# Inverse query and key norms of a cross attention: from GpSimd powers to ScalarE logarithm and exponential

### Which function is being tuned?

```
def rmsnorm(x, g, eps=1e-5):
    return x * rsqrt(mean(square(x), -1) + eps) * g
q = (layernorm(x) @ Wq).reshape(B, 32, 16, 128)
k = (ctx @ Wk).reshape(B, 257, 16, 128)
v = (ctx @ Wv).reshape(B, 257, 16, 128)
q, k = rmsnorm(q, gq), rmsnorm(k, gk)
scores = einsum('bqhd,bkhd->bhqk', q, k) / sqrt(128)
out = einsum('bhqk,bkhd->bqhd', softmax(scores), v)
x = x + out.reshape(B, 32, 2048) @ Wo
```

### What was edited?

The addition of epsilon and the power leave GpSimd. ScalarE makes `exp(-0.5 * ln(sum + eps))` in two instructions: for the queries on 128x16 values (twice), for the keys on 128x32 values (once for each of the 8 batch elements, both row halves together, where GpSimd worked on 128x16 twice). ScalarE does this two entries of the plan after the last product concerned. GpSimd keeps the splits and the multiplication of the queries; from the third batch element of the attention on, its split of the last probabilities comes before its split of the key norms. The norms of the last context row stay on GpSimd. One table set that has both logarithm and exponential is loaded by hand at the start, and the Silu table by hand in the second layer, right after the last use of Exp there.

```
-    SPLIT_ROW, SPLIT_LAST, KEY_NORM = 9, 5, 9
+    SPLIT_ROW, SPLIT_LAST, KEY_NORM = 9, 5, 7
 ...
+            def inverse_norms(g):
+                act.wait_ge(s_red, wide_use[("q", g, 1)] + 1)
+                wait(act, s_qn, g)
+                if g == 0:
+                    act.wait_ge(s_sel, 5)
+                act.activation(rq[:, :], ssq[:, :], ACT.Ln, bias=norm_eps[:, 0:1]).then_inc(s_rq, 1)
+                act.wait_ge(s_rq, 2 * g + 1)
+                act.activation(rq[:, :], rq[:, :], ACT.Exp, scale=-0.5).then_inc(s_rq, 1)
+
+            def inverse_key_norms(b):
+                two = slice(2 * b, 2 * b + 2)
+                act.wait_ge(s_red, wide_use[("k", b, 3)] + 1)
+                act.activation(rk[:, two, :], ssk[:, two, :], ACT.Ln, bias=norm_eps[:, 0:1]).then_inc(s_rk, 1)
+                act.wait_ge(s_rk, KEY_NORM * b + 1)
+                act.activation(rk[:, two, :], rk[:, two, :], ACT.Exp, scale=-0.5).then_inc(s_rk, 1)
+
+            act.preload_act_table_set("natural_log_exp_and_others")
             for q, (s, uses, product) in enumerate(plan):
                 if before(q):
                     square(before(q))
+                if q > 1 and before(q - 1) and before(q - 1)[0] == "q" and before(q - 1)[2] == 1:
+                    inverse_norms(before(q - 1)[1])
+                if q > 1 and before(q - 1) and before(q - 1)[0] == "k" and before(q - 1)[2] == Q4 - 1:
+                    inverse_key_norms(before(q - 1)[1])
 ...
             def query_norms(g):
-                pool.wait_ge(s_red, wide_use[("q", g, 1)] + 1)
-                pool.tensor_tensor(rq[:, :], ssq[:, :], norm_eps[:, 0:H], ALU.add).then_inc(s_rq, 1)
-                pool.wait_ge(s_rq, 2 * g + 1)
-                pool.tensor_tensor(rq[:, :], rq[:, :], minus_half[:, 0:H], ALU.pow).then_inc(s_rq, 1)
                 pool.wait_ge(s_rq, 2 * g + 2)
 ...
-            def inverse_norms(b, i):
-
-                at, n = 2 * b + i, KEY_NORM * b + 2 * i
-                pool.wait_ge(s_red, wide_use[("k", b, 2 * i + 1)] + 1)
-                pool.tensor_tensor(rk[:, at, :], ssk[:, at, :], norm_eps[:, 0:H], ALU.add).then_inc(s_rk, 1)
-                pool.wait_ge(s_rk, n + 1)
-                pool.tensor_tensor(rk[:, at, :], rk[:, at, :], minus_half[:, 0:H], ALU.pow).then_inc(s_rk, 1)
-                pool.wait_ge(s_rk, n + 2)
-
             def key_norms(b):
                 two = slice(2 * b, 2 * b + 2)
-                split_parts(pool, s_rk, KEY_NORM * b + 4, rk[:, two, :], zeros[:, :].rearrange("p (a h) -> p a h", h=H),
+                pool.wait_ge(s_rk, KEY_NORM * b + 2)
+                split_parts(pool, s_rk, KEY_NORM * b + 2, rk[:, two, :], zeros[:, :].rearrange("p (a h) -> p a h", h=H),
                             [rk3[:, two, i, 0:H] for i in range(3)], [resid[:, i, two, :] for i in range(2)])
 ...
             for n in range(B + LAG + 1):
                 a = n - LAG
-                if 1 <= n <= B:
-                    inverse_norms(n - 1, 1)
+                if 1 <= n <= B and a < 1:
                     key_norms(n - 1)
                 if n == 1:
                     query_norms(0)
 ...
                 if 1 <= a < B:
                     split_last(a - 1, a - 1, slice(0, Q4))
+                if n <= B and a >= 1:
+                    key_norms(n - 1)
 ...
                 if n == 3:
                     query_norms(1)
-                if n < B:
-                    inverse_norms(n, 0)
 ...
             last_taps(1, 1)
+            act.preload_act_table(ACT.Silu)
```

### What did one profiled run look like?

One profiled execution on the slowest core, in us unless ns is written; L12 is line 12 of the kernel. 1 busy time (PEld: TensorE's weight loads), 2 busy tenths in 40 slices (PEclk: granted clock), 3 DMA queues, 4 the chain that ended last, 5 costly groups with the idle time before them and its releaser, 6 DMA issues. The chain is left out here.

```text
span 377.1 us, 7845 instructions; the slowest of 8 cores (369.8 to 377.1 us)
## 1 busy us (share of the span) xinstructions
PE 315.9 (84%) x2993; PEld 204.8 (54%) x2994; DVE 242.2 (64%) x594; ACT 194.3 (52%) x389; POOL 206.3 (55%) x288
## 2 busy tenths in 40 slices
PE   0899797998999997999988879999897767499555
PEld 0334574454564544656866657776675653378322
DVE  0555217286856679660279787999789797046875
ACT  1246556385787795353049664875274440133052
POOL 6486999678996766732118464678715000257301
PEclk9999999899999999999999698999999999579965
DMA  7999910060000000500003990211220012000000
GB/s 118 309 324 288 212 52 1 0 238 1 0 2 0 0 4 0 222 0 2 0 3 80 272 356 10 59 30 33 45 70 3 0 41 59 16 2 3 0 3 28
DMA packets 21582, 27.20 MB, mean 72 GB/s; under 512 B 10152, under 2 KB 18600, under 8 KB 19880
## 3 DMA queue, kind: packets, MB, share of 16 engines
q1 hardware_dynamic: 21016, 26.63, 24.3%
q10 hardware_dynamic: 528, 0.07, 0.1%
HBM read 24.64 MB, written 2.03 MB: 71 GB/s over the span
## 5 line engine op out<-in xcount | busy, mean ns | idle before, releaser
L433 PE MATMUL xa_wide<-xa_wk,xa_ctxT 128*128 128x512 f32 x128 | 63.3, 622 | 11.3 <-DMA xa_wk<-in_L_xattn_Wk 11.0
L523 ACT ACTIVATE xa_sq<-xa_wide 128x1024 f32<-128x1024 f32 (+1 forms) x38 | 38.8, 1023 | 31.3 <-PE xa_wide L433 29.8
L718 POOL TENSOR_TENSOR xa_rk<-xa_rk,top_minus_half 128x16 f32<-128x16 f32 x16 | 47.2, 2951 | 1.3
L568 DVE TENSOR_REDUCE xa_ssk<-xa_sq 128x8 f32<-128x1024 f32 x32 | 38.7, 1212 | 7.5 <-ACT xa_sq L523 7.4
L433 PEld LDWEIGHTS xa_wide<-xa_wk,xa_ctxT 128*128 128x128 f32 x128 | 22.9, 196 | 31.3 <-issue 29.7
L1202 PE MATMUL da_banks<-da_xnT,da_wvg 128*128 128x256 f32 x128 | 30.5, 385 | 8.1 <-ACT dw_wq L1464 6.1
L1162 POOL TENSOR_TENSOR da_pairs<-da_pairs,dw_wq 128x512 f32<-128x512 f32 x8 | 10.2, 1272 | 45.3 <-ACT da_pairs L1472 45.3
L1202 PEld LDWEIGHTS da_banks<-da_xnT,da_wvg 128*128 128x128 f32 x128 | 23.3, 190 | 13.1 <-ACT dw_wq L1464 5.8
L600 DVE CUSTOM_DVE_ANT_0 xa_ssb<-xa_scores,xa_rkb 128x257 f32<-128x257 f32 x32 | 13.6, 424 | 21.5 <-issue 15.0
L1014 POOL TENSOR_TENSOR da_kq<-da_kq,da_shifted 128x496 f32<-128x496 f32 x14 | 17.5, 1248 | 16.4 <-DVE da_kq L1512 16.4
L1006 POOL TENSOR_TENSOR da_pairs<-da_prod 128x256 f32<-128x256 f32 x32 | 22.8, 730 | 6.6 <-DVE da_prod L1534 6.2
(11 more groups left out here) (276 smaller groups left out, 709.4 us busy)
## 6 DMA issues: line engine op xcount, KB each, us to landing
dw_wk<-in_L_xattn_Wq SPq DMA_DIRECT2D x1, 2048.0 KB, 14.5
xa_wo<-in_L_xattn_Wo SPq DMA_DIRECT2D x1, 2048.0 KB, 21.0
dw_wq<-in_L_attn_Wq SPq DMA_DIRECT2D x1, 2048.0 KB, 11.3
dw_wk<-in_L_attn_Wk SPq DMA_DIRECT2D x1, 2048.0 KB, 8.5
da_wo<-in_L_attn_Wo SPq DMA_DIRECT2D x1, 2048.0 KB, 12.4
da_wvg<-in_L_attn_Wv SPq DMA_DIRECT2D x1, 2048.0 KB, 18.3
da_wvg<-in_L_attn_Wg SPq DMA_DIRECT2D x1, 2048.0 KB, 21.0
dw_wk<-in_L_ffn_w_T SPq DMA_DIRECT2D x2, 704.0 KB, 6.5
```

Source lines behind the costliest of these rows:

```text
L433: mm = pe.matmul(out, ctxT[:, use[1], i * P:(i + 1) * P], wk[:, cols], start=True, stop=True)
L523: act.activation(sq[0:rows, n % 2, :], values, ACT.Square).then_inc(s_sq, 1)
L568: dve.tensor_reduce(dst[:, 8 * half:8 * half + 8], sq[0:rows, n % 2, :].rearrange("p (h d) -> p h d", d=DH), AX.X, ALU.add).then_inc(s_red, 1)
L718: pool.tensor_tensor(rk[:, at, :], rk[:, at, :], minus_half[:, 0:H], ALU.pow).then_inc(s_rk, 1)
```

### How long did it take before?

| what | value |
|---|---|
| time, median of 3 runs | 378.85 us (376.27 to 381.57) |
| time of the profiled execution | 378.86 us |
| its span, slowest core (core 2) | 377.1 us |
| spans of the 8 cores | 369.8 to 377.1 us |
| mean granted TensorE clock, core 2 | 0.945 |
| busy, whole span: PE / DVE / ACT / POOL | 315.9 / 242.2 / 194.3 / 206.3 us |
| busy, 40 to 60 us: PE / DVE / ACT / POOL | 17.72 / 3.77 / 11.30 / 18.59 us |
| busy, 120 to 140 us: PE / DVE / ACT / POOL | 19.83 / 14.21 / 16.33 / 11.67 us |
| key powers (L718), 16 of them | 47.2 us of POOL, 2951 ns each |

### Did it help?

The kernel now needs 0.87% less time.

The kernel after took 375.08 us (median of 15 runs, 374.13 to 377.42), the kernel before in the same series 378.85 us. The ratio is 0.9913, 95% interval 0.9892 to 0.9933: about 3.3 us faster by the ratio.

What follows compares the result with a forecast made beforehand. TensorE was taken to set the pace in the first 180 us, with gains only where it waits for GpSimd. 378.85 - 5.5 (three places, clock included) + 1.2 (ScalarE) = 374.5 us, range 369.5 to 379.0.

Steps and rivals of the forecast that it cites:

- two waits of TensorE at the start of the attention: TensorE's waits for GpSimd, 1.88 us for normalised queries and 1.90 us for the second batch element's split norms, both go.
- The clock behind the second wait: Four products after the split-norms wait at 64.66 us take 1.88 us in place of 2.82: 0.9 us back.
- The third place: TensorE's waits for the split of the last probabilities, 0.58 us at 144 us and about 0.2 at 159 us, go.
- ScalarE's price: Twenty added ScalarE instructions, about 0.6 us for each of 10 calls; 1.2 us of the 6 charged as lost time.
- The way to a slower kernel: All 10 ScalarE calls fall on the path at about 0.8 us, swallowing early gains: about 383 us; no separate chance given.

### Why was the prediction right, and which of its terms were not?

The prediction was 374.5 us (range 369.5 to 379.0), no change beyond 2% as the likeliest; 375.08 us was measured, ratio 0.9913. The direction and the size held, but that the time came within 0.6 us of the forecast is in part luck: a price for ScalarE that was not paid (1.2 us) and a clock term counted too low stood against a term of 0.8 us that brought nothing and two losses that were not foreseen.

**The main cause: two waits of TensorE at the start of the attention.** The prediction said that most of the 53 us of GpSimd's powers runs beside TensorE, and that the gain lies in a few places; the two large ones are TensorE's wait of 1.88 us for the first normalised query tile and of 1.90 us for the second batch element's split norms. Both went, on all eight cores, and the cause of the shorter time is that, with the clock that no longer falls behind the second. Counted from TensorE's first key product behind the first query products, the second of these places comes 3.57 us earlier; 0.2 us of the 3.78 went into a handoff with ScalarE (0.29 us) that TensorE now meets. That these two places are the cause is shown by a kernel that moves to ScalarE only the two calls which feed them: GpSimd stays busy for 196.4 of its 206.3 us, and the stage (from that same mark to TensorE's last output product) still falls from 151.8 to 148.2 us, compared on cores where the clock did not fall. Moving the key norms alone, 16 of 18 powers, gave a ratio of only 0.9965; moving the query norms alone, 2 of 18, gave 0.9929. The intervals of these two overlap, but the spans of cores 4 to 7 tell them apart (372.0 and 370.9 us, standard errors 0.2). GpSimd's total load does not explain that order.

**The clock behind the second wait: counted 0.9 us, measured 1.7 us on five of eight cores.** The prediction had read only the four products behind the wait (2.82 us in place of 1.88). The query products behind them also ran at the lower level: from the second norms to the third the kernel before took 19.1 us on the cores where the clock fell and 17.4 us on the others, and 17.4 us everywhere after the change. The Trainium skill (TensorE: Matmul & The Clock Gate, What's actually happening) says that the array's clock follows recent activity and that where the change falls varies from run to run; by that rule such a wait can cost more than itself, and not on every core, and the trace agrees.

**The third place: counted 0.8 us, brought none.** The waits for the split of the last probabilities (0.58 us near 140 us, 0.2 near 159) did go. But TensorE then waits for VectorE's copy a few microseconds later, behind a rounding of the feed-forward weights, and that wait grew from 1.91 to 2.51 us: the 0.6 us went straight into it. This is the step that failed: a wait was taken out of the sum without a look at what ends the next one.

**Not foreseen: the clock fell behind that longer wait, on all eight cores.** It cost about 1.7 us: the stretch from the output products behind that wait to the next transposed norms takes 11.98 us, and 10.29 us in the same kernel with two of VectorE's roundings of the feed-forward weights put one attention quarter later. So what the change won back in clock at 62 us it lost at 144 us. With the roundings out of the way the wait was 0.78 us, the clock stayed up, and the kernel reached 0.984 of the time before. The fall is not certain after such a wait: with only the key norms moved it came on two of eight cores behind the same 2.51 us. A further loss of 0.3 us was not foreseen either: near 82 us GpSimd's multiplication of the second query tile now holds up VectorE for 2.17 us in place of 1.46, and TensorE's wait for VectorE there grew from 0.95 to 1.28 us. That link is read from the traces; no run tests it by itself.

**ScalarE's price: charged 1.2 us, nothing measured for its instructions.** With the twenty instructions added to the kernel before, writing where nobody reads, the ratio was 1.0002 (0.9976 to 1.0028) and TensorE's waits were unchanged. What that run leaves out is the handoff of results that are read, the 0.2 us above. The logarithm on 128x32 takes 0.31 us and the exponential 0.23, and at their places ScalarE had that much to spare, even where it is busy for 16 of 20 us. The Trainium skill (ScalarE: Activation LUTs, What ACT_TABLE_LOAD costs) gives 280 ns plus 0.833 ns for each element of a row with a bias column, and 186 ns plus the same without one: 307 and 213 ns for 32 elements, and the trace agrees within 16 ns (medians of 316 and 229 ns on core 4).

**The way to a slower kernel** (all ten calls on the path at 0.8 us, 383 us) did not come: at nine of the ten calls the sums are ready when ScalarE gets there, and before the first query call it stands 0.37 us for them.

Summed along the stage, against a core of the kernel before on which the clock did not fall early: -3.57 for the two waits, +0.31 for the wait near 82 us, -0.65 and +0.60 at 140 and 144 us, +1.45 for the clock behind them less a wait of 0.18 that went. That is 1.86 us, and 1.85 is measured (151.81 to 149.96); against the cores where the clock had fallen, it is 3.5 us.

### What carries over to other kernels?

When an engine's work is made cheaper, list the places where the pacing engine waits for it, and leave the rest of the saving out: here 57.8 us of busy time held 4.5 us of such waits. For each wait removed look at the next one in the same engine's timeline, and ask who ends it and whether being earlier only makes it longer; if it does, that one has to be moved together with the change. A wait of 2 us in TensorE's stream should be priced with the slower stretch that can follow it.

### What did the runs show of the hardware?

- GpSimd's power costs 2.91 us for 16 elements in each partition, where its addition of the same shape takes 0.22 us. ScalarE's logarithm and exponential on twice as many elements take 0.31 and 0.23 us.
- GpSimd's multiplication of the query tile held up one of VectorE's instructions for all the rest of its own 3.61 us. The normalisation of 128x257 probabilities, from SBUF to SBUF, takes 0.34 us alone, and 1.46, 2.17, 2.96 and 3.66 us in four kernels, each time ending 0.15 us behind that multiplication. Not every VectorE instruction was held: its sums of 128x1024 squares, also in SBUF, took their usual 1.20 us beside it (73.70 us in the kernel after), and its multiplication of the scores out of PSUM took its usual 0.43 us beside the same multiplication (74.89 us in the kernel after). The Trainium skill (SBUF — State Buffer, SBUF: two separate sides) calls the port pair of the two engines an exclusive lock, in which the loser is blocked until the other's instruction ends; the trace agrees. Where the multiplication falls against VectorE's work went with 0.95 to 2.45 us of wait for TensorE: 1.8 us earlier against VectorE's work than in the kernel before made it 1.28 us, and with the query norms alone on ScalarE a new wait of 1.57 us came.
- TensorE's granted clock fell to the lower level after waits of 1.57 us (one of four cores, query norms alone moved), 1.90 us (five of eight cores in the kernel before, three of eight in the same kernel with the roundings moved), 1.91 us (one of eight), 2.45 us (two of four, key norms alone moved) and 2.51 us (eight of eight in the kernel after, two of eight with the key norms alone). The stage was 1.4 to 1.7 us longer for such a fall, and 0.7 us longer behind the wait of 1.57 us.
